# A one-core attention and expert kernel: early loads, last ids, first weight split, row scaling and late gathers moved

### What is the reference?

```
x = layernorm(x + attention(x))            # 8 heads of 32/64, decayed causal products, gate, projection
# experts
scores = softmax(xf @ gate_w.T); topv, topi = top_k(scores, 2); gates = topv / sum(topv)
loc  = running count of the tokens of an expert, first choices before second ones   # slot in the expert
valid = loc < cap                                            # cap = 2 * 4096 / 8
h  = relu(einsum(de, fc1_w) + fc1_b);  eo = einsum(h, fc2_w) + fc2_b       # per expert, 256 -> 1024 -> 256
out = layernorm(x + sum(eo[slot] * gates * valid))
```

### What does the change do?

- Early loads: the expert biases and the zeroing of the spare rows of acc_rows go from the start to the last batch; the first expert's weights (2 MB) are loaded in four parts, one per chunk of the second batch, and not at once.
- First expert's split into high and low parts: in the four steps of the last batch, and not after the attention.
- The last batch's ids are not scattered. The table of the seven batches before it is loaded one chunk earlier, and the last batch's ids and spreads are added by TensorE as products of one-hot marks (low seven bits of the slot by its high bits), which GpSimd and VectorE make. The end of the attention gets an order of its own on each engine. The first gather has a semaphore for each of its four parts.
- ScalarE, and not GpSimd, multiplies the expert rows by their gates.
- At the end, the gathers of the late rows add to a bias already there, those of the last unit are spread among the roots, one row in four of a group is normalised by VectorE, and the late roots are taken four rows at a time and not two.

```diff
-        def high_weights(act):
...
+        def high_weights(act, pieces):
+
+            act.wait_ge(expert_in, 64)
+            for piece in pieces:
                 c = slice(P * piece, P * piece + P)
                 act.activation(w1_hi0[:, :, c], w1_raw[:, :, c], ACT.Copy)
                 act.activation(w2_hi0[:, piece, :], w2_raw[:, piece, :], ACT.Copy).then_inc(whi_done, 1)
...
-        def low_weights(dve):
-            for piece in range(HB):
...
+        def sources(dve, table, table_spread, marks):
+            def chain(instruction):
+                in_turn(dve, instruction)
+
+            chain(dve.scalar_tensor_tensor(taken[:, :], iota8[:, 0, :], -float(CAP), count[:, 0:E], ALU.mult, ALU.add))
+            chain(dve.tensor_tensor(firsts[:, :].rearrange("p (e k) -> p e k", e=E), slot_no,
+                                    taken[:, :].unsqueeze(2).to_broadcast([P, E, CAP // P]), ALU.is_lt))
+            dve.wait_ge(ids_out, 1)
+            dve.wait_ge(table_done, NC)
+            both = [ids_t[:, o, :, :].rearrange("p j c -> p (j c)") for o in range(2)]
+            dve.tensor_tensor(both[0], both[0], table, ALU.add).then_inc(ids_added, 1)
+            dve.wait_ge(ids_added, 1)
+            chain(dve.tensor_tensor(part_a[:, :], ids_t[:, 0, 0, :], ids_t[:, 0, 1, :], ALU.subtract))
+            chain(dve.tensor_tensor(part_a[:, :], part_a[:, :], firsts[:, :], ALU.mult))
+            chain(dve.tensor_tensor(chosen_i[:, :], part_a[:, :], ids_t[:, 0, 1, :], ALU.add))
+            dve.tensor_scalar(source[:, :], chosen_i[:, :], N - 1, None, ALU.bitwise_and).then_inc(source_set, 1)
+            marks()
+            dve.tensor_tensor(chosen[:, :], part_a[:, :], ids_t[:, 0, 1, :], ALU.add)
+            dve.wait_ge(table_done, NC + 1)
+            dve.tensor_tensor(both[1], both[1], table_spread, ALU.add).then_inc(ids_added, 1)
+
+        def low_weights(dve, pieces):
+            for piece in pieces:
...
             for c in range(NC):
                 load_rows(Chunk(0, c))
 
-            sp.dma_start(v["b1_all"][:, :, :], v["b1"]).then_inc(v["bias_in"], 16)
-            sp.dma_start(v["b2_all"][:, :, :], bass.AP(v["b2"].tensor, 0, [[0, P], [D, E], [1, D]])).then_inc(v["bias_in"], 16)
-            sp.wait_ge(s["zero_set"], 2)
+            sp.wait_ge(s["zero_set"], 3)
             for j in range(TOPK):
                 half = slot_ids[j * SLOTS:(j + 1) * SLOTS, :].rearrange("(p c) o -> p (c o)", p=P)
                 sp.dma_start(half, blank[:, 0:SLOTS * 2 // P]).then_inc(s["ids_set"], 16)
-            for j in range(0, CAP, P):
-                sp.dma_start(acc_rows[N + j:N + j + P, :], blank[:, :]).then_inc(v["spare_set"], 16)
-
...
-                if isinstance(b, int) and b == 1 and c == 0:
-
...
-                    sp.dma_start(v["w1_raw"], v["w1T"][0]).then_inc(v["expert_in"], 16)
-                    sp.dma_start(v["w2_raw"], v["w2"][0]).then_inc(v["expert_in"], 16)
-
-            steps(sp, step)
+                if isinstance(b, int) and b == 1:
+                    if c == 0:
+                        for j in range(4):
+                            sp.wait_ge(*low_part[j])
+                        sp.wait_ge(s["gate_pe"], 4)
+                    if c < KD:
+                        sp.dma_start(v["w1_raw"][:, c, :], v["w1T"][0][:, c, :]).then_inc(v["expert_in"], 16)
+                    else:
+                        half = slice(HB // 2 * (c - KD), HB // 2 * (c - KD + 1))
+                        sp.dma_start(v["w2_raw"][:, half, :], v["w2"][0][:, half, :]).then_inc(v["expert_in"], 16)
+                if isinstance(b, int) and b == B - 1:
+                    if c == 0:
+                        every = bass.AP(v["b2"].tensor, 0, [[0, P], [D, E], [1, D]])
+                        sp.dma_start(v["b1_all"][:, :, :], v["b1"]).then_inc(v["bias_in"], 16)
+                        sp.dma_start(v["b2_all"][:, :, :], every).then_inc(v["bias_in"], 16)
+                    else:
+                        for j in range((c - 1) * 3, min(c * 3, CAP // P)):
+                            sp.dma_start(acc_rows[N + P * j:N + P * j + P, :], blank[:, :]).then_inc(v["spare_set"], 16)
+
+            def end():
+                step(B, 0)
+                for k in range(NC):
+                    sp.wait_ge(ids_sent[k], 32 * (B - 1))
+                sp.dma_start(v["ids"][:, :], slot_ids.rearrange("(c p) o -> c (p o)", p=P)).then_inc(v["ids_in"], 16)
+                step(B, 1)
+                step(B, 2)
...
+                if isinstance(b, int) and b == B - 1:
+                    v["high_weights"](act, (2 * c, 2 * c + 1))
...
-                v["high_weights"](act)
+                act.wait_ge(s["ids_turned"], 1)
+                act.activation(v["ids_t"][:, :, :, :].rearrange("p o j c -> p (o j c)"), ps_ids, ACT.Copy)\
+                   .then_inc(v["ids_out"], 1)
                 step(B, 2)
...
+            def fill(out_, marks, k):
+
+                for j in range(TOPK):
+                    c = slice(SLOTS // P * j, SLOTS // P * j + SLOTS // P)
+                    o = pe.matmul(out_[:, c], mark_low[k][:, j, :], marks[k][:, j, :], start=k == 0 and j == 0,
+                                  stop=k == NC - 1 and j == TOPK - 1, skip_group_check=True)
+                return o
 
             def step(b, c):
                 m0, m1, m2, m3 = (Chunk(b, c, lag) for lag in range(4))
...
-                    if m0.live:
...
+                    pe.wait_ge(s["t_out"], m0.n + 1)
+                    turn_gated(m1)
+
+            def end():
+
+                a, b, c = (Chunk(B - 1, c) for c in range(1, NC))
+                pe.wait_ge(s["rotated"], 2 * TILES)
+                pe.wait_ge(s["count_done"], a.n)
+                pe.matmul(ps_iota, ones_b[:, :], before_b[:, :], start=True, stop=True).then_inc(s["iota_out"], 1)
+                product(c)
+                pe.wait_ge(s["hot_done"], a.n + 1)
+                counts(a)
+                out_proj(b)
+                pe.wait_ge(s["gated_done"], c.n + 1)
+                turn_gated(c)
+                pe.wait_ge(s["hot_done"], b.n + 1)
+                pe.wait_ge(s["count_done"], b.n)
+                pe.wait_ge(s["iota_set"], 2)
+                counts(b)
+                out_proj(c)
+                pe.wait_ge(v["ids_in"], 16)
+                pairs_in = v["ids"][:, :].rearrange("c (p o) -> c o p", o=2)
+                for o in range(2):
+                    t = pe.transpose(ps_ids[:, P * o:P * o + P], pairs_in[:, o, :], ident)
+                t.then_inc(s["ids_turned"], 1)
+                pe.wait_ge(s["hot_done"], c.n + 1)
+                pe.wait_ge(s["count_done"], c.n)
+                counts(c)
+                for k in range(NC):
+                    if k < NC - 1:
+                        pe.wait_ge(s["mark_pool"], k + 1)
+                    else:
+                        pe.wait_ge(s["mark_dve"], 1)
+                    fill(table, mark_id, k).then_inc(v["table_done"], 1)
+                pe.wait_ge(s["mark_dve"], 2)
+                for k in range(NC):
+                    o = fill(table_spread, mark_spread, k)
+                o.then_inc(v["table_done"], 1)
+
...
+                if isinstance(b, int) and b == B - 1:
+                    v["low_weights"](dve, (2 * c, 2 * c + 1))
+
+            def cut(m):
+
+                dve.wait_ge(s["slot_done"], m.n + 1)
+                chain(dve.tensor_scalar(low_i[:, m.c, :], slot[:, m.c, :], P - 1, None, ALU.bitwise_and))
+                dve.tensor_copy(low_f[:, m.c, :], low_i[:, m.c, :])
+                dve.tensor_tensor(high_f[:, m.c, :], slot[:, m.c, :], low_i[:, m.c, :], ALU.subtract)\
+                   .then_inc(s["cut_done"], 1)
+
+            def mark_spreads():
+
+                dve.wait_ge(s["spread_set"], TILES)
+                for k in range(NC):
+                    for j in range(TOPK):
+                        c = slice(SLOTS // P * j, SLOTS // P * j + SLOTS // P)
+                        o = dve.tensor_scalar(mark_spread[k][:, j, :], iota_high[:, c], high_f[:, k, j:j + 1],
+                                              token[:, k, j, 1:2], ALU.is_equal, ALU.mult)
+                o.then_inc(s["mark_dve"], 1)
 
             def end():
 
@@ -849,42 +980,63 @@
                 slots(first)
                 place_sums(a)
                 sums(c)
-                slots(a)
+                dve.wait_ge(s["iota_out"], 1)
+                dve.tensor_copy(iota[:, :], ps_iota).then_inc(s["iota_set"], 1)
+                dve.tensor_scalar(iota_high[:, :], ps_iota, float(P), None, ALU.mult).then_inc(s["iota_set"], 1)
+                cut(first)
                 stats(b)
+                norm(c)
                 best_two(b)
                 best_at(b)
                 chosen(b)
-                norm(c)
+                slots(a)
+                gt_low(c)
+                cut(a)
                 shift(b)
                 spread(b)
                 place_sums(b)
-                gt_low(c)
                 slots(b)
```

(195 more changed lines are left out.)

175 lines of the change are left out of this document (75 added, 100 removed).

### What did one profiled run look like?

The page is one execution under the profiler, slowest core; times in us unless marked ns, Lnnn a source line. Parts: engine busy times, 40 slices in busy tenths (PEclk is TensorE's granted clock), DMA queues, the critical chain, the costliest instruction groups (busy, mean ns, idle before and its releaser), DMA issues.

```text
span 822.0 us, 16704 instructions
## 1 busy us (share of the span) xinstructions
PE 739.4 (90%) x5374; PEld 659.6 (80%) x5374; DVE 538.5 (66%) x1355; ACT 328.6 (40%) x674; POOL 557.8 (68%) x636
## 2 busy tenths in 40 slices
PE   4799799999999999994099999999999999999870
PEld 3688688888888888884079999999999999999760
DVE  7357568787888787875367574756667575753471
ACT  3334334444434444433034342434334342434492
POOL 3346668787878878775346767667676677767675
PEclk9889889999999999996589999999999999999995
DMA  7504612222222222111414335252524335222742
GB/s 233 207 14 85 135 46 66 65 64 63 65 63 64 64 64 58 54 42 31 144 30 135 51 55 140 44 141 47 149 46 122 75 51 139 40 46 47 260 188 75
DMA packets 55507, 72.11 MB, mean 88 GB/s; under 512 B 8094, under 2 KB 46750, under 8 KB 53280
## 3 DMA queue, kind: packets, MB, share of 16 engines
q1 hardware_dynamic: 41504, 53.60, 20.8%
q0 software_dynamic: 13952, 17.88, 12.3%
HBM read 49.24 MB, written 22.23 MB: 87 GB/s over the span
## 4 chain that ended last, share of the span: by engine, by line
PE 80%; DMA 5%; POOL 5%; issue 3%; ACT 3%; DVE 2%; SPq 1%; POOLq 0%; ACTq 0%; DVEq 0%
PE ps_h L1173 7%; PE ps_h L1174 6%; PE ps_h L1175 6%; PE ps_out L1173 6%; PE ps_out L1175 6%; PE ps_out L1174 6%; PE ps_o L513 6%; PE ps_mix L477 3%; PE ps_mix L479 3%; PE ps_mix L478 3%; DMA xt_raw<-in_xT 3%; PE ps_mix L599 2%; PE ps_o L519 2%; PE ps_t L610 2%; PE ps_y L477 2%
## 5 line engine op out<-in xcount | busy, mean ns | idle before, releaser
L1127 ACT ACTIVATE hidden<-ps_h,b_all 128x512 f32<-128x512 f32 x128 | 88.0, 687 | 181.5 <-PE ps_h L1175 152.9
L1173 PE MATMUL ps_out<-w_hi,h_hi 128*128 128x256 f32 x512 | 144.5, 282 | 5.2 <-DVE h_lo L1259 5.2
L1174 PE MATMUL ps_out<-w_lo,h_hi 128*128 128x256 f32 x512 | 144.4, 282 | 0.0
L1175 PE MATMUL ps_out<-w_hi,h_lo 128*128 128x256 f32 x512 | 144.3, 282 | 0.0
L1407 POOL DMA_INDIRECT acc_rows<-rows_out,acc_at_u x56 | 94.2, 1682 | 47.4 <-POOL rows_out L1404 36.6
L1257 DVE CAST h_hi<-hidden 128x512 fp32r<-128x512 f32 x112 | 54.7, 489 | 104.4 <-ACT hidden L1127 103.9
L1259 DVE TENSOR_TENSOR h_lo<-hidden,h_hi 128x512 fp32r<-128x512 f32 x128 | 92.0, 718 | 25.2 <-ACT hidden L1127 21.3
L1173 PEld LDWEIGHTS ps_out<-w_hi,h_hi 128*128 128x128 f32 x512 | 97.0, 190 | 11.8 <-DVE h_lo L1259 6.3
L1173 PE MATMUL ps_h<-xg_hi,w_hi 128*128 128x512 f32 x256 | 104.3, 408 | 0.8 <-DVE xg_lo L1249 0.6
L1404 POOL TENSOR_SCALAR rows_out<-rows_out,share_u 128x256 f32<-128x256 f32 x56 | 85.6, 1528 | 27.5 <-DVE rows_out L1363 27.5
L1174 PE MATMUL ps_h<-xg_lo,w_hi 128*128 128x512 f32 x256 | 101.9, 398 | 0.0
(11 more groups left out here) (184 smaller groups left out, 1743.8 us busy)
## 6 DMA issues: line engine op xcount, KB each, us to landing
landing<-in_w1T SPq DMA_DIRECT2D x8, 1024.0 KB, 4.8
landing<-in_w SPq DMA_DIRECT2D x8, 1024.0 KB, 7.1
xt_raw<-in_xT SPq DMA_DIRECT2D x32, 128.0 KB, 4.8
x_tok<-in_xk SPq DMA_DIRECT2D x32, 128.0 KB, 2.2
x_again<-in_xT SPq DMA_DIRECT2D x32, 128.0 KB, 3.5
acc_rows<-x SPq DMA_DIRECT2D x32, 128.0 KB
x_rows<-x SPq DMA_DIRECT2D x32, 128.0 KB
acc_all<-acc_rows SPq DMA_DIRECT2D x8, 512.0 KB, 9.8
```

What stands on the lines that cost most here:

```text
L1127: act.activation(hidden[:, k % 2, :], ps_h[k % 2][:, :], ACT.Relu, bias=bias).then_inc(s["relu_done"], 1)
L1173: pe.matmul(out_, a_hi, b_hi, start=first, stop=False, skip_group_check=True)
L1174: pe.matmul(out_, a_hi, b_lo, start=False, stop=False, skip_group_check=True)
L1175: return pe.matmul(out_, a_lo, b_hi, start=False, stop=last, skip_group_check=True)
```

### How fast was the old version?

| | |
|---|---|
| time, median of 3 runs | 820.57 us (817.91 to 820.98) |
| profiled execution: its own time / span of the trace | 823.77 / 822.0 us |
| busy, share of the span | PE 90%, DVE 66%, POOL 68%, ACT 40% |
| HBM read / written | 49.24 / 22.23 MB |
| 0 to 40 us: PE busy, DMA share | 23.43 us, 0.72 |
| 80 to 120 us: PE busy, granted clock | 35.18 us, 0.87 |
| 160 to 340 us (attention): PE, DVE, ACT busy | 180.00, 143.47, 78.09 us |
| 368 to 414 us (between the phases): PE busy, granted clock | 13.67 us, 0.60 |
| 440 to 600 us (experts): PE, DVE, ACT, POOL busy | 160.00, 102.13, 60.30, 110.90 us |
| 800 to 822 us (end): PE busy | 0.00 us |

### What was predicted before the run?

TensorE was taken to bound the steady stretches, with time to win only where it waits: start and weights load 6 + 9, between phases 12, end 10, less 3 for the split, 34 us in all, so 787 us (775 to 801).

### What happened to the run time?

Run time went down by 3.0%.

The changed kernel takes 797.49 us (median of 4, 795.42 to 799.77) against 820.78 us (4 runs of the kernel before): a ratio of 0.9703, with a 95% interval of 0.9665 to 0.9742. The profiled execution took 796.03 us, its span is 794.1 us.

A forecast was written before the change was run, and what follows sets the result against it.

The forecast's parts named there:

- Start: At the kernel's start, an activation load queues behind bias loads and spare rows; moving these away gains 6 us.
- The slow TensorE behind the gap: At the start, TensorE runs slowly after waiting for activations; counted within the 6 us gain, with no size of its own.
- Load behind 2 MB of weights: In attention, a load waits 17.60 us behind expert weights, 4.83 undisturbed; four parts gain 9 of the 12.8 us difference.
- Between the phases: Between attention and experts: GpSimd's scatters and token steps 3 us, landing and table load 8 net, first parts turned early 1.
- Weight split in the last batch: In attention's last batch, the split costs about 3 us, with VectorE already four fifths busy.
- The end: At the kernel's end, the bias addition, two of four root rounds and eight of ScalarE's 32 row passes go: 10 us together.
- The way it could have become slower: In the experts, ScalarE's in-order scaling holds the next ReLU, 3.4 us in each of 14 units: 48 us, 835 us; slower 0.03.
- ScalarE's row scaling: In the steady stretches, where TensorE never stops, ScalarE's row scaling and GpSimd's relief should not show.

### Why was the prediction right, and where its terms were off?

The prediction was 787 us (775 to 801) and faster; the kernel took 797.49 us, against 820.78 us before. The main cause of the gain is what was forecast: transfers that stood between TensorE and its work left the path, in two places. With the early loads alone put back the kernel took 812.4 us, and with the last batch's ids alone put back to a scatter in HBM 811.0 us, 15 and 13.5 us above the changed kernel (by the ratios to the kernel before, timed beside each, 13.5 and 13.4 us). The forecast sum was 34 us, the medians show 23 us and the two profiled executions 28 us. The gap lies in the term for the end, which was 8 us too big; it is partly made up by the start.

- **Start, forecast 6 us.** A load of activations waited in the queue of transfers behind 2 MB of biases and spare rows. The first chunk's sum came 8.5 us earlier in the changed kernel's trace, and 6.3 to 8.5 us earlier over six traces with the changed start. With the loads put back it came 9.0 us later again. Right in kind and a little small. The slow TensorE behind the gap, which the forecast named, is there: the granted clock, a mean over its levels of 1.2 and 2.4 GHz, was 0.85 of full speed from 40 to 60 us before, and 1.00 after.
- **Load behind 2 MB of weights, forecast 9 us.** The wait was 17.60 us in the kernel before and 16.95 us with the weights loaded at once again; in four parts it leaves the chain. Five chunks took 61.62 us before, 52.29 after, 60.84 with the loads put back: 8.6 to 9.3 us. The forecast took the wait less the 4.83 us of an undisturbed load, 12.8 us, and 9 of these without a working for the rest, so that the size came out so well is in part luck. In the trace before, TensorE was idle for 4.8 us from 80 to 100 us, and its granted clock was 0.82 from 100 to 120 us; after, it was busy throughout at 1.00. The Trainium skill says in "DMA: Bandwidth & Descriptors", "Queues, rings and completion order", that one issuing engine's transfers share a ring on each transfer engine and are taken in ring order; these waits of 17.60 and 16.95 us agree.
- **Between the phases, forecast 12 us.** The ids of the last batch no longer go to HBM and back (7.04 us to land, 2.05 us to load), and GpSimd's scatters no longer stand ahead of its root. With the scatter put back, the way from the residual sum of the last batch's second chunk to the first ReLU of the experts was 12.7 us longer. The weight split that left VectorE and ScalarE there is not the reason, since it stayed away in that run.
- **Weight split in the last batch, forecast a loss of 3 us.** The price was read from VectorE being four fifths busy on average. It measured 5.7 us: the last batch took 51.95 us with the split and 46.21 without. That the last batch grew by only 3.2 us between the two kernels (48.75 before) does not bear out the forecast 3 us, since the scatters that left gave 2.5 us back in the same stretch. In the trace the subtractions stand ahead of the work that TensorE's next matmuls wait for, and each step runs at 11.4 to 12.2 us where 10.0 to 10.9 was usual. The average share did not price it; the place in the order did. It is no mistake of the change, though: with the split moved behind the attention, 7.7 us were lost there, and the kernel took 799.31 us, no better than the changed one.
- **The end, forecast 10 us: this is the step that failed.** From the last unit's rows (ScalarE's first copy of the last 512 gathered rows) to the end it took 60.19 us before and 58.46 after: 1.7 us, hardly more than the spread of that end over four traces (58.4 to 60.0 us). The forecast took off the bias addition and two root rounds (5 us) and eight of ScalarE's rows (5 us). It did not price what came in their place.
  - *Up to the last root.* In the kernel before, ScalarE did pace part of this stretch: it fills the chain of waits from 778 to 793.5 us. With less work on ScalarE the pace went to a circle of GpSimd and VectorE: gather, root, VectorE's row, its split for TensorE, its statistics, next gather. From GpSimd's first late gather to its last root it took 32.0 us before and 35.1 after. The eight gathers, which now add, took 14.4 us and not 7.7, and four of them stand between the roots. With the last four gathers plain, the end was 2.5 us shorter.
  - *Behind the last root.* It took 24.0 us before and 24.2 after, though the bias addition and two root rounds are gone: VectorE's sums and statistics of the last unit now stand there, because VectorE's row of the last group waits for the last root ahead of them. With that fourth row back on ScalarE it took 22.4 us, and the end was 2.2 us shorter.
  - *What saved the end* was not forecast. The prediction spoke of ScalarE's row scaling only in the steady stretches, where it indeed shows nothing (344.17 and 344.01 us), and put it at nothing at the end. But GpSimd, freed of scaling, sends its last early scatter sooner, and its first late gather started 5.1 us sooner against the last unit's rows than before. With the scaling back on GpSimd it came 6.0 us later, the end took 64.86 us, 6.4 longer than after the change and 4.7 longer than before, and the kernel took 803.44 us. So the rearranged end by itself lost time. Without a gain that the prediction did not know of, the time would have stood at the upper edge of its range of 801 us (803.44 us, or 799.6 us by the ratio to the kernel before, timed beside it): that part of being right is luck.
- **The way it could have become slower** was that ScalarE's in-order scaling holds the next ReLU, up to 48 us. It cost nothing in the steady experts: 160.00 us of TensorE's work in 160, with ScalarE's busy time up from 60.30 to 74.29 us.

What stays open: which part of the loss at the end belongs to the order of the gathers and which to their own length. Plain gathers and the fourth row on ScalarE gave 2.5 and 2.2 us, each from one trace with a spread of 1.6 us; they were not tried together and may overlap.

### What carries over to other kernels?

When work moves from one engine to another, price it three times: in the steady stretch, in the order of the engine that takes it, and at the next place where the two phases meet, since a freed engine starts the following chain sooner (6.4 us here, from a move that changed nothing in the steady state). Price a load that a step waits for by the bytes ahead of it in its queue; here 2 MB cut into four parts, one per step, left the path. And when work leaves the end of a kernel, ask which engine paces each stretch of it, and which one will pace it then: here a relieved ScalarE handed the pace to a circle of GpSimd and VectorE, and behind the last root other work moved into the place of what had gone.

### What did the runs show of the hardware?

- A gather with addition holds GpSimd longer than a plain one: the first four late gathers took 1.54 to 1.57 us each with addition, and 0.95 to 1.01 us without it in the kernel before.
- A gather's time on GpSimd depends on what VectorE has under way when it starts. In the changed kernel the gathers between the roots took 2.13 to 2.21 us where VectorE's subtraction (h_lo, two operands from SBUF) had started 0.04 to 0.10 us ahead of them; the one that started within 0.01 us of it took 1.67 us. With the fourth row on ScalarE the subtraction started 0.4 to 0.8 us behind the first three gathers and was all but over at the fourth, and they took 1.67 to 1.69 us. The changed kernel first, then the one with the fourth row on ScalarE (start us, us, engine, line, operation):

```profile
753.90 0.68 DVE L1429 TENSOR_TENSOR h_lo<-hidden,h_hi 128x512 fp32r<-128x512 f32 x1
753.94 2.19 POOL L1571 DMA_INDIRECT late_in<-acc_rows,source  x1 [0.47 <-DVE fmean L1467]
```

```profile
763.67 1.69 POOL L1568 DMA_INDIRECT late_in<-acc_rows,source  x1 [0.46 <-issue]
764.08 0.69 DVE L1428 TENSOR_TENSOR h_lo<-hidden,h_hi 128x512 fp32r<-128x512 f32 x1 [0.98 <-ACT hidden L1284]
```

- The longer gathers fit a sum: the 0.58 to 0.64 us that was left of the subtraction, plus the 1.54 us of an early gather, make 2.12 to 2.18 us. With 16 subtractions in a row, 4.88 us were left when a plain gather started; with 0.95 us for the gather that makes 5.83, and it took 5.85 us. No run moved the subtractions alone, so this is read from the traces and not shown by a change.
- The Trainium skill says in "SBUF — State Buffer", "SBUF: two separate sides", that VectorE and GpSimd share a port pair as an exclusive lock, and that GpSimd cannot write the descriptors of its transfers while VectorE runs an operation in a mode that uses both ports. The 5.85 us bear on that, though no run shows whether these subtractions run in such a mode. The kernel before does not fit it as simply: beside the same subtractions there, two scatters of ids took 1.09 and 0.97 us. Why the gather was held and the scatters were not, no run here shows.
